# A new step table, joined state weighing on GpSimd, and direct signals of PSUM banks in a decoder layer

**Trace summary.** The page is one execution under the profiler, slowest core; times in us unless marked ns, Lnnn a source line. Parts: engine busy times, 40 slices in busy tenths (PEclk is TensorE's granted clock), DMA queues, the critical chain, the costliest instruction groups (busy, mean ns, idle before and its releaser), DMA issues.

```text
span 1126.8 us, 10594 instructions
## 1 busy us (share of the span) xinstructions
PE 855.8 (76%) x2958; PEld 337.5 (30%) x2968; DVE 1029.3 (91%) x861; ACT 762.9 (68%) x1147; POOL 689.3 (61%) x387
## 2 busy tenths in 40 slices
PE   8953788784699689987669689888469567666995
PEld 3321233331143333432124234333124223222332
DVE  3699999999989988999999988999998999999866
ACT  4476666665766776897756787786766676776614
POOL 1066666666657655777667655587665756686533
PEclk9977899997899899999789899999779868787998
DMA  6344344544632444343743433254742353145000
GB/s 185 88 111 109 91 115 112 145 112 135 176 101 58 110 112 102 100 118 89 216 120 84 113 102 99 61 154 104 217 100 66 86 145 77 40 107 153 10 0 38
DMA packets 58474, 120.08 MB, mean 107 GB/s; under 512 B 12208, under 2 KB 18480, under 8 KB 58416
## 3 DMA queue, kind: packets, MB, share of 16 engines
q1 hardware_dynamic: 57696, 119.34, 40.3%
q10 hardware_dynamic: 720, 0.08, 0.0%
HBM read 48.07 MB, written 4.19 MB: 46 GB/s over the span
## 4 chain that ended last, share of the span: by engine, by line
issue 38%; DVE 32%; PE 21%; ACT 7%; POOL 1%; DVEq 1%; DMA 0%; SPq 0%; POOLq 0%; ACTq 0%
DVE st L773 20%; PE dense L881 12%; DVE dBu L765 3%; PE dense L949 3%; PE dense L918 3%; DVE x L709 2%; ACT dA L551 2%; PE dense L974 1%; DVE steps L751 1%; DVE hs L737 1%; DVE dense L863 1%; ACT L539 1%; PE dense L912 1%; ACT L528 1%; DVE xsc L829 1%
## 5 line engine op out<-in xcount | busy, mean ns | idle before, releaser
L443 POOL TENSOR_TENSOR st<-st,Cb 128x1024 f32<-128x1024 f32 x256 | 597.9, 2356 | 398.4 <-issue 234.1
L773 DVE TENSOR_TENSOR_SCAN st<-dA,dBu 128x1024 f32<-128x1024 f32 x256 | 570.2, 2267 | 0.4 <-ACT dA L551 0.4
L551 ACT ACTIVATE dA<-rep,Aneg 128x511 f32<-128x511 f32 x512 | 329.2, 710 | 92.0 <-DVE st L773 85.5
L765 DVE TENSOR_TENSOR dBu<-rep,Bb 128x1024 f32<-128x1024 f32 x256 | 329.4, 1331 | 23.8 <-issue 7.3
L881 PE MATMUL dense<-xTs,Win 128*128 128x512 f32 x504 | 232.9, 606 | 8.2 <-DVEq L740 8.2
L918 PE MATMUL dense<-st,sel 128*32 128x512 f32 x1024 | 125.5, 629 | 31.5 <-POOL st L443 31.2
L881 PE MATMUL dense<-wide,hs 128*128 128x512 f32 x256 | 123.4, 640 | 33.1 <-issue 33.0
L881 PEld LDWEIGHTS dense<-xTs,Win 128*128 128x128 f32 x504 | 96.2, 194 | 136.0 <-issue 135.3
L949 PE MATMUL dense<-pj,Win 128*128 128x512 f32 (+1 forms) x192 | 97.0, 652 | 28.9 <-issue 13.0
L551 ACT ACT_TABLE_LOAD x63 | 80.8, 1283 | 10.7 <-DVE st L773 6.4
L903 PE MATMUL dense<-ident,small 128*128 128x128 f32 x112 | 21.5, 327 | 82.8 <-ACT small L593 55.5
(11 more groups left out here) (109 smaller groups left out, 758.7 us busy)
## 6 DMA issues: line engine op xcount, KB each, us to landing
rep<-steps SPq DMA_DIRECT2D x512, 128.0 KB, 2.4
Win<-w_in SPq DMA_DIRECT2D x64, 256.0 KB, 2.9
wide<-w_out SPq DMA_DIRECT2D x4, 2048.0 KB, 9.9
Win<-w_conv SPq DMA_DIRECT2D x24, 256.0 KB, 2.8
xTs<-xT SPq DMA_DIRECT2D x3, 1024.0 KB, 5.5
x<-x SPq DMA_DIRECT2D x3, 1024.0 KB, 8.5
out<-x SPq DMA_DIRECT2D x12, 256.0 KB, 2.0
wide<-w_x SPq DMA_DIRECT2D x4, 640.0 KB, 5.0
```

Of the source, the lines that this page charges most:

```text
L443: nc.gpsimd.tensor_tensor(s, s, Cb[:, j, :], ALU.mult).then_inc(s_p, 1)
L551: nc.scalar.activation(dA[:, u % 2, j, 1:T], rep[:, u % REPS, 0, 1:T], ACT.Exp, scale=Aneg[:, u % UNITS, j:j + 1]).then_inc(s_dA, 1)
L765: V.tensor_tensor(dBu[:, j, :], rep[:, u % REPS, 1:2, :].to_broadcast([P, JH, T]), Bb[:, j, :], ALU.mult).then_inc(s_mul, 1)
L773: V.tensor_tensor_scan(st[:, u % RING, j, :].rearrange("p j t -> p (j t)"), dA[:, u % 2, j, :].rearrange("p j t -> p (j t)"), dBu[:, j, :] ...
```

**Old kernel.**

- median of 3 runs (lowest to highest): 1128.71 us (1128.16 to 1129.67)
- profiled execution: time, span: 1128.71 us, 1126.8 us
- VectorE (DVE) busy: 1029.3 us (91%)
- TensorE matmuls (PE) busy: 855.8 us (76%)
- ScalarE (ACT) busy: 762.9 us (68%)
- GpSimd (POOL) busy: 689.3 us (61%)
- TensorE's granted clock, mean: 0.891 of full speed

**Reference program.**

```python
hidden, gate = split(x @ W_in)                    # 1024 channels each
hidden = silu(causal_conv(hidden, 4 taps) + bias)
dt, Bm, Cm = split(hidden @ W_x)                  # 128, 16 and 16 columns
dts = softplus(dt @ W_dt + b_dt)
dA  = exp(dts * A)                                # channel x state x time
dBu = dts * Bm * hidden
state = dA * state + dBu                          # a scan over 512 times
y = (sum_over_states(state * Cm) + hidden * D) * silu(gate)
x = layernorm(x + y @ W_out)
x = layernorm(x + (softmax((ctx @ Wq + bq) @ (ctx @ Wk + bk).T) mixes the rows of x))
x = layernorm(x + int8_linear(x))
```

**Modification.** There are three parts. The table of steps (where each product of the dense work stands) is new, and the product that multiplies by the gate is finished one step earlier. GpSimd multiplies all four groups of states of a unit by C in one instruction of 2048 elements in place of two of 1024, after both scans of the unit; the last unit keeps its halves. The instruction that reads a PSUM bank raises the bank's semaphore itself; the wait for its own end, the separate increment and the second semaphore are gone, and whoever waited for the second semaphore waits for the bank's. The hunks left out do the latter at the other readers (softplus, the exponent of the scores).

```diff
@@ -40,23 +40,23 @@
 
 
 
-REST = {"wo": [2, 5, 6, 7], "q": [1], "k": [3], "en": [8, 9, 11, 12], "at": [10, 11, 13, 14],
-        "xt": [13, 14, 16, 18], "av": [15, 17, 19, 21], "qt": [18, 20, 22, 24], "ff": [19, 21, 23, 25]}
+REST = {"wo": [2, 3, 7, 8], "q": [5], "k": [1], "en": [7, 9, 10, 11], "at": [10, 12, 14, 14],
+        "xt": [13, 13, 15, 17], "av": [15, 17, 19, 19], "qt": [17, 20, 22, 23], "ff": [19, 21, 23, 27]}
 REST_BESIDE = {"q": [22], "k": [22], "en": [23, 23, 26, 27], "at": [26, 27, 28, 29], "wp": [27, 28, 29, 30]}
 REST_AFTER = {"wo": [3, 4, 5, 6], "xt": [5, 6, 7, 8], "av": [6, 7, 8, 9], "qt": [9, 10, 11, 12],
               "ff": [10, 11, 12, 13]}
 
-HID_AT = [9, 10, 13, 14, 17, 18, 21, 22]
-CONV_AT = [10, 11, 14, 15, 18, 19, 22, 23]
+HID_AT = [6, 9, 10, 13, 15, 17, 21, 23]
+CONV_AT = [9, 10, 13, 14, 17, 18, 22, 24]
 DT_AT = 25
 BC_AT = 26
 B_AT = 30
-C_AT = [30, 30, 31, 31]
+C_AT = [31, 31, 31, 31]
 
 Z_AT = 2
 GATE_AT = 3
 SUM_AT = 0
-FINISH_AT = 1
+FINISH_AT = 0
 AHEAD = 4
 DU_LAG = 2
 NORM_LAG = 1
...
@@ -298,6 +293,13 @@
         def product_read(eng, key):
             slot, n = turn[key]
             eng.wait_ge(s_free[slot], n + 1)
+
+        def hidden_ready(eng, b, e):
+
+            if b:
+                product_read(eng, ("c", b, e))
+            else:
+                eng.wait_ge(s_hs, e + 1)
 
         def spread_read(eng, kind, u, h):
 
@@ -431,23 +433,25 @@
                     pool.wait_ge(s_masks, 5 + n)
                 nc.gpsimd.affine_select(out=sel[:], in_=sel[:], compare_op=ALU.not_equal, fill=1.0,
                                         base=32 * d, pattern=[[-1, P]], channel_multiplier=1).then_inc(s_masks, 1)
-            def weigh_states(u, h):
-
-                spread_read(pool, "sc", u, h)
-                pool.wait_ge(s_scan, NH * u + h + 1)
-                if h and u + 1 < NB * UNITS:
+            def weigh_states(u):
+
+                for h in range(NH):
+                    spread_read(pool, "sc", u, h)
+                if u + 1 < NB * UNITS:
+                    pool.wait_ge(s_scan, NH * (u + 1))
                     pool.wait_ge(s_mul, NH * (u + 2))
                     pool.wait_ge(s_du, step_inputs_before(u + 2))
-                j = slice(JH * h, JH * h + JH)
-                s = st[:, u % RING, j, :]
-                nc.gpsimd.tensor_tensor(s, s, Cb[:, j, :], ALU.mult).then_inc(s_p, 1)
+                    s = st[:, u % RING]
+                    nc.gpsimd.tensor_tensor(s, s, Cb[:], ALU.mult).then_inc(s_p, NH)
+                else:
+                    for h in range(NH):
+                        pool.wait_ge(s_scan, NH * u + h + 1)
+                        s = st[:, u % RING, JH * h:JH * h + JH, :]
+                        nc.gpsimd.tensor_tensor(s, s, Cb[:, JH * h:JH * h + JH, :], ALU.mult).then_inc(s_p, 1)
 
             rows = []
             for b, g in STEPS:
                 u = UNITS * b + g + 1
-                scanned = 0 <= u < NB * UNITS
-                if scanned:
-                    weigh_states(u, 0)
                 for key in rows:
 
                     n = norm[key]
@@ -470,8 +474,8 @@
                         nc.gpsimd.tensor_tensor(x_i, x_i, bias_bc, ALU.add).then_inc(s_xb, 1)
                     if key in norm:
                         rows.append(key)
-                if scanned:
-                    weigh_states(u, 1)
+                if 0 <= u < NB * UNITS:
+                    weigh_states(u)
 
         NMASKS = 4 + 1 + 7
 
...
@@ -525,9 +529,7 @@
             def convolved(b, i):
 
                 ps, free = full(("c", b, i))
-                nc.scalar.activation(hs[:, b % 2, i, :], ps, ACT.Silu, bias=cb[:, i:i + 1]).then_inc(s_hs, 1)
-                act.wait_ge(s_hs, NE * b + i + 1)
-                act.sem_inc(free, 1)
+                nc.scalar.activation(hs[:, b % 2, i, :], ps, ACT.Silu, bias=cb[:, i:i + 1]).then_inc(free, 1)
 
             def soft(b, e):
 
...
@@ -643,9 +643,7 @@
                     elif kind == "g":
 
                         ps, free = full(key)
-                        nc.scalar.activation(temp_slot(key), ps, ACT.Silu).then_inc(s_gate, 1)
-                        act.wait_ge(s_gate, NE * kb + i + 1)
-                        act.sem_inc(free, 1)
+                        nc.scalar.activation(temp_slot(key), ps, ACT.Silu).then_inc(free, 1)
                     elif kind == "w":
                         integers(key, WfT[:, :, i * P:(i + 1) * P])
                     elif kind == "ws":
@@ -657,7 +655,8 @@
                     elif kind in ("sb", "sc"):
 
                         if kb:
-                            act.wait_ge(s_mul if kind == "sb" else s_p, NH * UNITS * kb - (NH - 1 - i // JH))
+                            act.wait_ge(s_mul if kind == "sb" else s_p,
+                                        NH * UNITS * kb - (NH - 1 - i // JH if kind == "sb" else 0))
                         copied(key, (Bb if kind == "sb" else Cb)[:, i, :], lambda ps: ps)
                     elif kind in "qk":
                         n = "qk".index(kind)
...
@@ -701,19 +698,19 @@
 
                 return V.tensor_scalar(dst, src, inverse, ROUND, ALU.mult, ALU.add)
 
-            def add_rows(key, x_i, ps):
+            def add_rows(key, x_i, ps, free):
 
                 n = norm[key]
                 if n >= 4:
                     normalized(dve, norm_keys[n - 4])
                 V.scalar_tensor_tensor(x_i, ps, 1.0, x_i, ALU.mult, ALU.add,
-                                       accum_out=rowsum[:, n % 4:n % 4 + 1]).then_inc(s_sum, 1)
-                dve.wait_ge(s_sum, n + 1)
+                                       accum_out=rowsum[:, n % 4:n % 4 + 1]).then_inc(free, 1)
 
             def last_moments(key, x_i):
 
                 n = norm[key]
                 c = slice(n % 4, n % 4 + 1)
+                product_read(dve, key)
                 link(V.tensor_scalar(nmean[:, c], rowsum[:, c], -1 / H, None, ALU.mult))
                 link(V.scalar_tensor_tensor(squares[:], x_i, nmean[:, c], x_i, ALU.add, ALU.mult,
                                             accum_out=rowsq[:, c]))
@@ -733,18 +730,16 @@
             def finish(b, e):
 
                 ps, free = full(("y", b, e))
-                dve.wait_ge(s_gate, NE * b + e + 1)
+                product_read(dve, ("g", b, e))
                 V.tensor_tensor(hs[:, b % 2, e, :], ps, ta[:, temp[("g", b, e)] % TEMPS, :],
-                                ALU.mult).then_inc(s_y, 1)
-                dve.wait_ge(s_y, NE * b + e + 1)
-                dve.sem_inc(free, 1)
+                                ALU.mult).then_inc(free, 1)
 
             def step_inputs(key):
 
                 _, b, e = key
                 n = NE * b + e
-                dve.wait_ge(s_dt, n + 1)
-                dve.wait_ge(s_hs, n + 1)
+                product_read(dve, key)
+                hidden_ready(dve, b, e)
                 if n >= 3:
                     for v in range(NQ * (n - 3), NQ * (n - 2)):
                         dve.wait_ge(s_rep[v % REPS], 64 * (v // REPS + 1))
...
@@ -847,10 +842,11 @@
                             dve.wait_ge(s_xr, 16 * (kb + 1))
                         ps, free = full(key)
                         if kind == "wp":
-                            link(V.tensor_tensor(x_i, ps, x_i, ALU.add))
+                            V.tensor_tensor(x_i, ps, x_i, ALU.add).then_inc(free, 1)
                         else:
-                            add_rows(key, x_i, ps)
-                        dve.sem_inc(free, 1)
+                            if kind == "wo" and kb == LAST:
+                                product_read(dve, ("wp", kb, i))
+                            add_rows(key, x_i, ps, free)
                         if kind != "wp" and kb == LAST:
                             last_moments(key, x_i)
                         if kind == "av":
@@ -956,7 +951,8 @@
                         first_x_product(NE - 1)
                     elif kind == "dt":
                         pe.wait_ge(s_wx, 16 * (kb + 1))
-                        pe.wait_ge(s_hs, NE * (kb + 1))
+                        for e in range(NE):
+                            hidden_ready(pe, kb, e)
                         product(key, [(Wx[:, e, 0:TR], hs[:, kb % 2, e, :]) for e in range(NE)])
                     elif kind == "bc":
 
@@ -997,7 +993,8 @@
                         end = EARLY if kind == "wp" else NE
                         if i == 0:
                             pe.wait_ge(s_wout, 16 * (kb + 1))
-                            pe.wait_ge(s_y, NE * kb + end)
+                            for e in range(first, end):
+                                product_read(pe, ("y", kb, e))
                         product(key, [(hs[:, kb % 2, e, cols], Wout[:, e, :]) for e in range(first, end)])
                     elif kind in "qk":
                         pe.wait_ge(s_ctx, 48 * (kb + 1))
```

(21 more changed lines are left out.)

**Outcome.** New time over old: 0.9617, so faster.

The changed kernel takes 1085.72 us (median of 4 runs, 1084.88 to 1086.56) against 1128.57 us of the kernel before on the same chip: a ratio of 0.9617, 95% interval 0.9605 to 0.9630.

The account below looks back on a forecast made before the run. VectorE was taken to bound the kernel wherever units are scanned. From 1128.7 us, 13 us for the joined instruction and 11 us for direct signals left 1104.7 us; the forecast was 1104 us, range 1090 to 1120.

Parts of the forecast that it names:

- What bounds the kernel: Wherever units are scanned: VectorE sets the time, busy 91% of the span, with two dBu multiplies and two scans per unit.
- I count it as zero, since VectorE waits little for TensorE between the units: Dense work on TensorE: the new step table mostly moves it away from steps where a state sum is due; 0 us.
- Finishing one step earlier costs nothing by itself: Gating of a state sum: one step earlier adds no wait, since the ring of states already makes the next unit wait.
- The direct signals: VectorE after row additions and gatings: waits for its own end go, 7.1 and 2.9 us ahead of dBu; 11 us in all.
- The joined instruction: GpSimd weighing states: one fixed cost of 0.19 us goes, overlap falls from 0.54 to 0.35 us, saving 13 us.
- The 37 us: VectorE's 256 dBu multiplies: average 1331 ns against 1185 clean, 256 x 0.146 = 37 us lost where GpSimd ends late.
- The forecast's strongest way to slower: State sums start after the whole last unit is weighed; VectorE waits 1.5 us at 32 sums, 48 us, about 1152; slower 0.09.
- the two zeros: The new step table and the gating one step earlier: each was given no effect on the time, 0 us.

**Why the prediction was wrong.**

**The outcome.** The kernel became 42.9 us faster, 3.8%. The largest part of it is the direct signalling of the PSUM banks: alone in the kernel before it took the time from 1128.1 to 1107.3 us, 20.8 us. The gating (VectorE's product of a state sum with its gate) moved one step earlier took 9.5 us alone, the new table of steps 6.7 us, and the joined GpSimd instruction 4.3 us. These make 41.3 us, so the parts nearly add up. In VectorE's timeline the signals took away gaps of up to 0.3 us and gave overlap back, the gating and the table each took about 8 us of longer gaps, the gating 4.1 us of the dBu multiplies too, and the joined instruction shortened the dBu multiplies. TensorE's granted clock doesn't explain the longer gaps: its mean over the span was 0.891 of full speed before and 0.886 with the table alone, where they fell all the same.

**What bounds the kernel: right.** The prediction said that VectorE sets the time wherever units are scanned. The scans took 570.2 us before and after; of the 44.3 us by which the time from the first dBu multiply to the last scan fell, 43.8 us are VectorE's idle time, its overlap between instructions, and its multiplies.

**"I count it as zero, since VectorE waits little for TensorE between the units": the step that failed most, with the one on the gating.** It was said of the table. In VectorE's timeline of the kernel before, gaps of over 0.3 us, nearly all of them waits for TensorE, add up to 33.3 us, 3% of the time. They are few, 13, and look small beside 1029 us of work, but on the engine that sets the end they count: with the new table alone they fell to 25.1 us and the kernel to 1121.4 us; with the old table put back into the changed kernel it took 1092.0 instead of 1085.7 us. A part of them stood in the page before: 23.8 us of idle time ahead of the dBu multiplies, of which the forecast priced the 10.0 us of waits for the own end. Most of the rest were waits for state sums on TensorE.

**"Finishing one step earlier costs nothing by itself": nearly true, but half of it.** The waits for state sums while units are scanned did grow, from 11.2 to 13.8 us, but whether the earlier step brings anything was never asked. The gated product is what the first output projection of a batch reads, and until the gating has read the state sum, the sum holds a PSUM bank. At the start of a batch in the kernel before, TensorE stood idle for 10.79 us until the gating, projected for 8.66 us, and VectorE waited 1.88 us for that with a row addition, which adds a product to the rows of the layer. With the gating one step earlier and nothing else changed, TensorE was idle for 3.13 us there, VectorE had no wait at that place, and the kernel took 1118.7 us. With the gating alone put back in the changed kernel, that took 1098.5 instead of 1085.7 us.

**The direct signals: right mechanism, size 11 us where 20.8 us were measured.** The forecast took away VectorE's wait for its own end, and read the term from two such waits ahead of the dBu multiplies, 10.0 us together, with 1 us for the smaller ones. It left out how much other instructions wait as well (107 gaps of up to 0.3 us held 16.3 us), and that an instruction which need not wait doesn't just follow but begins ahead of the end of the one before: the multiplies behind a gating started 0.08 us before its end, where a row addition had left 0.24 us idle. Both together were 0.28 us for each of the 69 waits that went. The Trainium skill says in "VectorE: DVE Perf Modes", section "The DRAIN you can't avoid", that a semaphore after each of eight chained copies cost nothing extra. Here the engine also waited for that semaphore before it raised another one, and the measurement decides: without wait and second semaphore the kernel was 20.8 us faster.

**The joined instruction: mechanism right in part, size 13 us where 4.3 us were measured.** The forecast let the instruction save one fixed cost, took a third off its overlap with the next dBu multiplies, and priced that as a third of 37 us. The 37 us were a slip: they set the mean length of one multiply (1331 ns), which overlaps the other one of its pair, against half of a clean pair (1185 ns). By pairs it is 329.4 / 128 = 2.57 us against 2.37 us, 26 us in all. Of these the joined instruction alone in the kernel before took 7.9 us (329.5 to 321.6 us), near a third, but not in the way forecast: 2.2 us are one pair at the start of the run, and for the other pairs that begin under GpSimd the mean overlap fell from 0.52 to 0.44 us, a sixth. GpSimd's instruction does become shorter, 4.66 to 4.52 us rather than by the estimated 0.19 us, but in most cases it starts 0.10 us later behind the multiplies that it waits for (0.23 against 0.13 us). The forecast also had nothing for what was lost again: longer waits grew by 1.1 us, and the work behind the last scan by 2.3 us, since GpSimd has one half product more to do by then.

That a GpSimd instruction which ends late lengthens the multiplies fits these sizes: in the kernel before, the 64 pairs that began under it took 2.75 us on average, and the others 2.37 us, but for one of 4.51 us. In that one GpSimd began 0.27 us after the first multiply of the pair; its half product took 3.15 us in place of 2.35 us, and the second multiply, at 3.39 us in place of 1.23 us, ended 1.09 us after GpSimd. The 241 scans, with one operand in PSUM, that had GpSimd's state products beside them for most of their time took 2267 ns on average, the 8 that had hardly any 2274 ns. The Trainium skill says in "SBUF — State Buffer", section "SBUF: two separate sides", that a VectorE instruction with two SBUF inputs and a GpSimd instruction that reads SBUF hold their shared ports one at a time; the trace agrees in that one pair, and for the rest so far as the multiplies, which read two SBUF tiles, lose 0.38 us for a mean overlap of 0.52 us.

**The other side, state sums that come late: small.** The forecast's strongest way to slower was 1.5 us at each of 32 sums. Before, VectorE waited 15.4 us for sums, 11.2 us of it while units are scanned. After the change the gating waits for a sum five times, 14.9 us in all, 8.4 us of it while units are scanned. With the joined instruction alone one wait of 0.95 us was new, and the last one, behind the last scan, grew from 4.2 to 6.5 us.

**The sum.** The terms for the signals (11 us) and the joined instruction (13 us) were off by almost the same amount in opposite senses, 9.8 us too little and 8.7 us too much, so it is luck that 24 us for the two came near the 25.1 us measured. Nearly all that is left of the miss is the two zeros, for the gating and the table, 9.5 and 6.7 us alone. Open is why the joined instruction starts 0.10 us later behind the multiplies, and how much of the gating's part comes from the earlier projection and how much from the bank; no run took these apart.

**What to carry to other kernels.**

On the engine that sets the end, add up every gap, also those under 0.3 us and the few long ones, before a term is called zero: here they held 50 us of 1129. Let the instruction that reads a buffer raise the buffer's semaphore itself, and count a removed wait as its gap plus the overlap that comes back. When a consumer moves earlier, ask who reads its result and who gets its buffer next, not only whether it will have to wait.

**What was not expected of the hardware.**

VectorE's instructions overlap by about 0.08 us at their ends when no wait stands between them (the multiplies at 485.10 began before 485.18, the end of the gating). A GpSimd product of 2048 elements per partition took 4.52 us against 4.66 us for two of 1024, but behind a dBu multiply the longer instruction began 0.10 us later, which took back most of the saving; behind the product that forms the step inputs it began 0.17 us later, as the shorter one did. And a GpSimd product and a multiply with two SBUF inputs that met in full made a pair of multiplies last 4.51 us in place of 2.37 us, far more than the 0.38 us of the pairs that met GpSimd's end.
